# Five of 138 output stores split into three DMAs of 48, 68 and 12 rows

## What was changed

For pairs 24, 48, 72, 96 and 120 the single store of 128 rows becomes three stores, of rows 0 to 47, 48 to 115 and 116 to 127, issued one behind the other on the same queue. The first increments the semaphore of its stage buffer, the second and the third a semaphore each of their own. VectorE waits for these two as well before it writes again a buffer that held such a pair, and the queue waits for them at the end. All else stays.

```diff
+UNEVEN_EVERY = 24
+UNEVEN_ROWS = (48, 68, 12)
...
+        parts_stored = [sem(f"parts_stored{k}") for k in range(1, len(UNEVEN_ROWS))]
+
+        uneven = range(UNEVEN_EVERY, n_pairs, UNEVEN_EVERY)
...
                 sp.wait_ge(multiplied, p + 1)
-                sp.dma_start(out[p], stage[:, p % STAGE_RING, :]).then_inc(stored[p % STAGE_RING], 16)
+                top = UNEVEN_ROWS[0] if p in uneven else P
+                sp.dma_start(out[p][:top, :], stage[:top, p % STAGE_RING, :]
+                             ).then_inc(stored[p % STAGE_RING], 16)
+                if p in uneven:
+                    for n, part in zip(UNEVEN_ROWS[1:], parts_stored):
+                        sp.dma_start(out[p][top:top + n, :], stage[top:top + n, p % STAGE_RING, :]
+                                     ).then_inc(part, 16)
+                        top += n
 
             for r in range(STAGE_RING):
                 sp.wait_ge(stored[r], 16 * len(range(r, n_pairs, STAGE_RING)))
+            for part in parts_stored:
+                sp.wait_ge(part, 16 * len(uneven))
...
                     dve.wait_ge(stored[p % STAGE_RING], 16 * (p // STAGE_RING))
+                    if p - STAGE_RING in uneven:
+                        for part in parts_stored:
+                            dve.wait_ge(part, 16 * (uneven.index(p - STAGE_RING) + 1))
```

More of the change, by code:

```diff
@@ L64, in pair_products @@
     n_pairs = len(pairs)
-    assert emb == P and rows % BANK == 0 and out.shape[0] == n_pairs and n_pairs % PARCEL == 0
+    assert emb == P and rows % BANK == 0 and out.shape[0] == n_pairs and n_pairs % PARCEL == 0 and sum(UNEVEN_ROWS) == P
     cuts = rows // BANK
```

## The computation

```python
xi = x[:, pi, :]
xj = x[:, pj, :]
p = jnp.einsum('bpe,pef->bpf', xi, W) * xj
```

## The kernel as it stood

| What | Value |
|---|---|
| median of 3 runs | 284.15 us |
| the profiled execution, its own time | 285.12 us |
| its span on the slowest core (core 2) | 283.5 us |
| spans of cores 0, 2, 4, 6 | 283.4, 283.5, 282.4, 282.7 us |
| spans of cores 1, 3, 5, 7 | 276.8, 276.6, 278.2, 277.9 us |
| TensorE busy | 211.3 us (75%) |
| VectorE busy | 168.8 us (60%) |
| queue of the stores and loads | 93.99 MB, 96.3% of 16 engines |
| HBM, over the span | 331 GB/s |
| chain that ended last | TensorE 37%, DMA 35%, the DMA queue's issues 17%, VectorE 6% |

### One profiled run, no edit

One profiled execution on the slowest core, in us unless ns is written; L12 is line 12 of the kernel. 1 busy time (PEld: TensorE's weight loads), 2 busy tenths in 40 slices (PEclk: granted clock), 3 DMA queues, 4 the chain that ended last, 5 costly groups with the idle time before them and its releaser, 6 DMA issues.

```text
span 283.5 us, 3057 instructions; the slowest of 8 cores (276.6 to 283.5 us)
## 1 busy us (share of the span) xinstructions
PE 211.3 (75%) x816; PEld 147.4 (52%) x816; DVE 168.8 (60%) x138; ACT 40.4 (14%) x81; POOL 77.0 (27%) x84
## 2 busy tenths in 40 slices
PE   0179800000599999999999999999999999999910
PEld 0047600000478766666666666666577666667600
DVE  0038200000688787777777787778778778778760
ACT  0153300000013311211211121112111121111000
POOL 0088410000026432432342234225222252222000
PEclk9999965555599999999999999999999999999975
DMA  6999999999999999999999999999999998999991
GB/s 147 318 328 353 335 347 336 309 310 367 373 349 332 354 357 344 354 342 344 348 350 348 348 349 345 344 351 337 346 339 347 348 346 336 342 336 337 355 384 48
DMA packets 25791, 94.17 MB, mean 332 GB/s; under 512 B 2864, under 2 KB 2864, under 8 KB 25776
## 3 DMA queue, kind: packets, MB, share of 16 engines
q1 hardware_dynamic: 25776, 93.99, 96.3%
HBM read 21.63 MB, written 72.35 MB: 331 GB/s over the span
## 4 chain that ended last, share of the span: by engine, by line
PE 37%; DMA 35%; SPq 17%; DVE 6%; issue 2%; DVEq 0%
PE products L206 35%; DMA out<-stage 35%; SPq L117 10%; SPq L120 7%; DVE stage L222 6%; PE products L188 1%; DVEq L221 0%; DVEq L217 0%; SPq L125 0%; DVEq L220 0%
## 5 line engine op out<-in xcount | busy, mean ns | idle before, releaser
L222 DVE TENSOR_TENSOR stage<-products,x_sb 128x1024 f32<-128x1024 f32 x138 | 168.8, 1225 | 105.4 <-DMA out<-stage 65.2
L206 PE MATMUL products<-left_hi,w_lo 128*128 128x512 f32 x264 | 91.0, 426 | 45.3 <-DVE stage L222 41.2
L169 POOL TENSOR_TENSOR w_lo<-w_sb,w_hi 128x256 fp32r<-128x256 f32 x69 | 51.0, 741 | 178.2 <-ACT w_hi L147 178.2
L206 PEld LDWEIGHTS products<-left_hi,w_lo 128*128 128x128 f32 x264 | 42.6, 190 | 81.1 <-issue 78.2
L206 PE MATMUL products<-left_lo,w_hi 128*128 128x512 f32 x264 | 83.0, 396 | 0.0
L206 PE MATMUL products<-left_hi,w_hi 128*128 128x512 f32 x264 | 82.2, 393 | 0.0
L147 ACT ACTIVATE w_hi<-w_sb 128x256 fp32r<-128x256 f32 x69 | 28.7, 418 | 202.2 <-PE products L206 192.2
L206 PEld LDWEIGHTS products<-left_lo,w_hi 128*128 128x128 f32 x264 | 50.1, 190 | 11.5
L206 PEld LDWEIGHTS products<-left_hi,w_hi 128*128 128x128 f32 x264 | 50.0, 189 | 11.5
L162 POOL TENSOR_TENSOR left_lo<-x_sb,left_hi 128x1024 fp32r<-128x1024 f32 x11 | 26.4, 2401 | 4.3 <-ACT left_hi L138 4.3
L188 PE MATMUL products<-x_sb,w_sb 128*128 128x512 f32 x24 | 13.4, 685 | 13.7 <-DMA w_sb<-w 13.2
## 6 DMA issues: line engine op xcount, KB each, us to landing
out<-stage SPq DMA_DIRECT2D x138, 512.0 KB, 11.0
x_sb<-x SPq DMA_DIRECT2D x24, 512.0 KB, 18.5
w_sb<-w SPq DMA_DIRECT2D x16, 512.0 KB, 18.9
w_sb<-w SPq DMA_DIRECT2D x1, 640.0 KB, 20.3
```

The source lines that it names most:

```text
L169: nc.gpsimd.tensor_tensor(w_lo[:, k % SPLIT_RING, :], w_sb[:, at], w_hi[:, k % SPLIT_RING, :].bitcast(F32), AluOpType.subtract).then_inc(w ...
L206: done = nc.tensor.matmul(products[:, p % product_ring, cut], stationary, moving[:, s % LEFT_RING, cut], start=m == 0, stop=m == len(passe ...
L222: nc.vector.tensor_tensor(stage[:, p % STAGE_RING, :], products[:, p % product_ring, :], x_sb[:, j, :], AluOpType.mult).then_inc(multiplie ...
```

## Expected

From 80 to 260 us TensorE (busy 58 to 59 of every 60 us) and the DMA engines (share 0.94 to 1.03) were taken as almost level limits. Five uneven pairs at 1.6 us make 8: 284.15 + 8 = 292 us, range 287 to 297.

## On the chip

Run time stayed within half a per cent, up by 0.46%.

The changed kernel took 285.44 us (median of 22 runs, 284.56 to 286.92) beside 284.33 us for the kernel before in the same sessions (22 runs): ratio 1.0046, 95% interval 1.0031 to 1.0061. That is 1.1 us slower by the medians and 0.46% by the ratio, where 292 us was forecast. A ratio leaves out the executions in which one die ran longer at a lower clock than the other, a median takes all of them, so the two can differ a little. The profiled execution took 285.43 us; its slowest core is core 5 with a span of 283.9 us.

The account below looks back on a forecast made before the run.

Parts of the forecast that it names:

- full price: On the four fullest DMA engines: 13 more rows per uneven pair with nothing regained, 11 to 12 us over the five, an upper bound.
- The bytes stay the same, 68 rows go to four engines and 12 to twelve: In the split stores: bytes unchanged, equal shares assumed, so four engines get 21 rows in place of 8, the others 3 or 4.
- The price of 2.2 to 2.4 us per uneven pair: On the four fullest DMA engines: 13 more rows, at 0.17 to 0.19 us a row, cost 2.2 to 2.4 us.
- The ten more issues cost nothing: On the store queue: ten more issues at 0.33 us each cost nothing, since it issues once in 1.5 us.
- TensorE can regain almost nothing, since it has 2 to 3% of slack: Between two uneven pairs: TensorE, with 2 to 3% of slack, can regain only about 1 us per 24 pairs.
- The net loss of 1.6 us per uneven pair, 8 us in all: At the kernel's end: after some regaining, each of five uneven pairs costs 1.6 us, 8 us in all.

## Afterwards

### Why the prediction was wrong

The forecast was 292 us (287 to 297): four DMA engines get 13 rows more at each of five uneven pairs, 11 to 12 us at full price, of which 8 us would reach the end. Measured were 285.44 us, 1.1 us more than before (ratio 1.0046), and on a second chip 0.8 us less (ratio 0.997). The main cause: the stalls come as forecast, 12.65 and 13.6 us of VectorE's waiting in five pieces on cores 1 and 0 on the second chip, but the stages regain far more between two uneven pairs than the forecast allowed. The even cores, which set the time before, regain all of it (core 0 ended at 282.2 us, the median of the even cores before was 283.4 us). The odd cores regain about half (core 1: 282.8 us against 277.4 us), and they had ended 6 us before the even ones, so that most of their loss doesn't reach the time. It does reach it in part: in the first sessions the odd cores caught up with the even ones (medians 282.3 and 282.5 us), and an odd core was the slowest in 9 of 22 runs.

- *The bytes stay the same, 68 rows go to four engines and 12 to twelve.* Right. The packets under 512 B rose by 80, 16 + 4 + 12 - 16 for each of five pairs. Three DMAs of 48, 64 and 16 rows, which divide evenly over the engines, gave 1.001 (0.9998 to 1.0023). So whatever the uneven split does comes from the shares, not from more DMAs.
- *The price of 2.2 to 2.4 us per uneven pair.* Right in size: VectorE's stalls on core 1 on the second chip were 2.2 to 3.1 us, with some 0.3 us of ordinary idle time in each. With an uneven pair every 8 pairs the kernel took 40 us more, 2.4 us each, but that agrees by chance: there the stalls were longer (4.1 us on core 3), with four engines moving 20 GB/s each and not 26, and 1.6 us of each was regained.
- *The ten more issues cost nothing.* Right within the noise, by the same even split.
- *"TensorE can regain almost nothing, since it has 2 to 3% of slack."* This step failed. It was read from TensorE's busy share, 58 to 59 us of 60. That share counts a matmul that is stretched or waits as busy. The timeline before had the true number: two matmuls every 0.45 us, so six, a pair, take 1.36 us, against a pace of 1.53 us. The slack is 11%, 4 us per 24 pairs and not 1 us (on the odd cores, with a pace of 1.45 us, 2 us). VectorE needs 1.23 us a pair, and a DMA engine can do a row of 4 KB in 0.168 us (16 x 4096 B / 389 GB/s) where the pace gives it 0.19 us. All three can run faster than the kernel's pace, and behind a stall they do: seven pairs in 8.35 us on core 1, in place of 10.2 us. TensorE doesn't always: in the second stall on cores 0, 1 and 2 it waited 2.4 to 2.8 us for VectorE, and from 152 to 155 us its granted clock was 0.52 to 0.57, close to the lower of its two levels (1.2 of 2.4 GHz); it did 7 matmuls in those 3 us.
- *The net loss of 1.6 us per uneven pair, 8 us in all.* This is the term that the failed step mis-sized. It measured 0.2 us (1.1 us over five), and -0.2 us on the second chip. The loss isn't a price per pair but a matter of distance: 2.4 us each with 8 pairs between, 0.3 us with 16 (288.97 us, ratio 1.0094), near zero with 24; and 0.8 us each when all five stand in a row (290.62 us, ratio 1.0141).
- *The metric.* The forecast took the slowest core alone, as if it were bound by itself. In the kernel before, the two cores of each pair 0 and 1, 2 and 3 and so on moved 340 to 350 (even) and 349 to 359 GB/s (odd) from 80 to 260 us, and ended 4 to 7 us apart. On the second chip the change cost the odd cores 3.8 us and the even ones gained 1.1 us: the mean of all cores rose by 1.2 us while the slowest fell by 0.9 us. The even split left the gap at 5.5 us. Why the even cores gain isn't shown. That the fast core's stalls hand bandwidth to its neighbour would fit and was not isolated. The Trainium skill, "HBM Reference", section "Specifications (TRN2)", says of the two cores of a domain that they share its bandwidth, about 358 GB/s each, 716 together. The pairs' sums over these 60 us windows, 698 to 701 GB/s, lie 2% under it, and the halves are not equal. But from 226 to 230 us, behind a stall, cores 0 and 1 on the second chip moved 407 and 406 GB/s, each counted from its own start: over a few us a core isn't held to such a share.
- *The end of the kernel.* Not in the forecast. Before, on an even core, a DMA share of 0.13, two engines' worth, worked alone for the last 4 us. Splitting only the last pair's store made the kernel 0.66 us faster (ratio 0.9977), as much as 4 rows less on the late two would. Each of the five uneven pairs takes 4 or 5 rows off twelve engines, so that a part of what the four lose the late ones may gain. No run separates this from the neighbour's bandwidth.
- *Clock.* The first profile of the change ran at 0.83, and there a pair took TensorE 1.58 us (granted clock 0.81) until 186 us. On core 2 this set the pace and the first three uneven pairs made no stall over 1 us; on core 5 the first two made 2.0 and 1.6 us, on core 0 2.9 and 2.8 us. The fall came at 25 us, before any uneven store. On the second chip the changed kernel had 0.89, near the 0.91 of before.

Open: why the change is 0.46% slower in the first sessions and 0.3% faster on the second chip. The clock differs between the two, 0.82 and 0.89 on average, but for the runs of the kernel before in the first sessions no clock is recorded but the one of its profile (0.91). That a lower clock alone makes the kernel slower is not borne out: on the chip of the even split the kernel before had two cores at 0.83 in 5 of 23 runs, and there the even core ended at 282.1 us on average and not at 284.4, the odd one at 279.3 and not at 278.8. All eight cores at 0.83 were never recorded with the kernel before.

### What to carry to other kernels

An uneven DMA delays its own landing by the full time of its fullest engine, but costs the end only what the stages can't regain before the next one: take the pace, take each stage's own fastest time for one tile from back-to-back instructions in the timeline (not from its busy share), and multiply the difference by the tiles between two disturbances. Here that was 0.17 us x 24 = 4 us against 2.4 us. It is a guide and no formula: for 16 pairs it gives 2.7 us, no loss, where 0.3 us was measured, and for 8 pairs 1.4 us, a loss of 1.0 us, where 2.4 us was measured and the four engines ran slower. Look at all cores first: when two neighbours end 6 us apart, most of what slows the early one costs the kernel nothing, until it has caught up.

### What the hardware showed that was not expected

- Four engines alone ran slower than four of 16 in one kernel and not in the other. With an uneven pair every 8 pairs, one phase of each cycle had a DMA share of 0.22 and 70 GB/s on core 3: 0.22 x 16 = 3.5 engines at 20 GB/s each. On core 2 it was worse, 0.23 and 55 GB/s, 15 GB/s each. The phase with all engines had 24 GB/s each (share 1.00, 389 GB/s). With an uneven pair every 24 pairs, on the second chip, a stall on core 1 had 0.28 and 115 GB/s, 26 GB/s each, as much as the two late ones at the kernel's end (0.13, 53 GB/s). Why isn't known.
- With an uneven pair every 8 pairs the issues took longer: the median of a whole store's issue rose from 332 to 1034 ns on its slowest core, that of a part from 366 to 1210 ns. That the queue is held up when much is outstanding on four engines fits, and wasn't tested.

```profile
L132 SPq DMA_DIRECT2D out<-stage x138: 330/1034/3872, 52.9 to 314.0; - x138
L136 SPq DMA_DIRECT2D out<-stage x34: 399/1210/2119, 76.1 to 312.9; - x34
```

- The DMA engines don't finish together: on an even core of the kernel before, a share of 0.13, two of 16, worked on for some 4 us after the rest, though the packet count says that every store used all 16.
